# An attention block on one core: each group of value matmuls moved two steps later, directly ahead of a projection slot

## The chip, the core and the metric

The kernel runs on one core of a Trainium2 chip. The metric is the device time of one execution in microseconds (us). A core has a matrix engine (TensorE, PE in the rows), a vector engine (DVE), a scalar engine (ACT), GpSimd (POOL) and a queue engine (SP) that issues DMAs. Each works through its own instructions in order, and semaphores order them between engines. All matmuls write to PSUM, which has 8 banks of 128 x 512 fp32 values.

## The reference

One transformer block over x of 8 batches x 512 rows x 256 features, 16 heads of 16 features, hidden size 1024:

```python
xn = _modulate(_layernorm(x, ln1_w, ln1_b), shift_a, scale_a)
q, k, v = xn @ wq + bq, xn @ wk + bk, xn @ wv + bv      # 16 heads of 16
attn = jax.nn.softmax(jnp.einsum('bhqd,bhkd->bhqk', q, k) / math.sqrt(hd), axis=-1)
out = jnp.einsum('bhqk,bhkd->bhqd', attn, v)
x = x + (out @ wo + bo)
xn = _modulate(_layernorm(x, ln2_w, ln2_b), shift_f, scale_f)
x = x + (gelu(xn @ w1 + b1) @ w2 + b2)
```

## The kernel before

The order of the work is written out by hand. Attention comes first, for all batches, then the MLP for all batches. Attention is cut into **units** of four heads (`G = 4`), four units to a batch, 32 in all. A pipeline step s works on several units at once, and each step has 16 **turns** t. `batch(i)` holds four steps (g = 0 to 3, s = 4i + g); the hardware loop runs it for batches 1 to 6, batches 0 and 7 are written out, and a last call with i = 8 drains the pipeline.

In each turn TensorE makes one tile of scores of unit s (L909, 128 queries x 512 keys, into one of three `scores` banks) and one tile of transposed, shifted scores of unit s - 2 (L924, 128 keys x 512 queries, into one of two `shifted` banks). DVE reduces each scores tile to a row maximum (`neg_max`, L728). ACT turns each shifted tile into `probs` with an exponential (L471). So there are two rings:

- A scores tile waits until the maximum of the tile that last used its bank is taken (three tiles back, with an exception of two tiles back at two places where one batch ends and the next begins).
- The shifted tile of turn t waits until the exponential of turn t - 2 is done.

In even turns the scores tile comes first, in odd ones the shifted tile. The two use different row halves of the array.

Four turns' exponentials (`probs` of four heads for 128 keys, kt = t // 4) feed one **group of value matmuls**, `sum_values` (L897: 4 heads, fp32, each on 32 of the array's columns). The groups kt = 0, 1, 2 of unit s - 2 stand behind turns 6, 10 and 14, and the group kt = 3 of unit s - 3 behind turn 2 of the next step. `probs` has two buffers, kt % 2, so the exponential of turn 0, 4, 8 or 12 waits (semaphore `pv_ok`) for the group that read the same buffer eight turns before. In step s these are, for turns 0, 4, 8, 12: group 2 of unit s - 3, group 3 of unit s - 3, group 0 of unit s - 2, group 1 of unit s - 2.

**Projection slots** (`project`) stand behind turns 0, 4, 8 and 12 of some steps. Per batch: g = 0 has q and k of this batch's second half at turns 8 and 12; g = 1 has two halves of v at 0 and 4 and two transposes of the next batch's input (`turn_x`) at 8 and 12; g = 2 has q and k of the next batch's first half at 8 and 12; g = 3 has `turn_attn` at 0 and 8 and `project_out` at 4 and 12. At turns 0 and 4 of g = 0 and g = 2 there is no projection. ACT takes each result right behind the exponential of the same turn (`take_qk`, `take_v`, `take_x`, `take_attn`).

Behind turn 2 stands `turn_max` (L877), the transpose of the maxima. ACT copies its result (`m_hi`, L479) and then the finished value sums (`take_pv`, L455). Behind turn 8 stands `turn_pv` (L886), the transpose of those sums. The MLP part (L1088, L544, L547) comes behind all of this.

Of the kernel before, what the change touches and what calls it, by code (L numbers as in the profile page):

```python
# [16 lines left out]
def cond_transformer_block(nc, x, cond, ln1_w, ln1_b, ln2_w, ln2_b, wq, bq, wk, bk, wv, bv, wo, bo,  # L17
# [24 lines left out]
    T = S // P  # L42
    C = D // P
    FT = F // P
    G = 4
    UB = N_HEADS // G
    UNITS = B * UB
    TILES = G * T
    LAG = 2
# [9 lines left out]
    with ExitStack() as ctx:  # L59
# [114 lines left out]
        def live(n, end):  # L174

            return not isinstance(n, int) or 0 <= n < end

        def wait(eng, s, value):

            if not isinstance(value, int) or value > 0:  # L180
                eng.wait_ge(s, value)
# [9 lines left out]
        def shifted_ring(i):  # L191

            return shifted if live(i, B) else shifted + scores[0:2]

        def steps(i):

            return UB if live(i, B) else UB - 1
# [45 lines left out]
        def prob_tile(t):  # L243

            kt, e, pair = t // G, t % 2, t % G // 2
            return kt, e, pair, PAIRS * e + pair
# [167 lines left out]
        def _(act):  # L414
# [4 lines left out]
            def take_x(b, c, bank=work):  # L419

                wait(act, x_turned, 2 * b + c + 1)
                wait(act, gain_ok, b + 1)
                act.activation(xm_hi[:, c, :], bank[:, :], ACT.Identity,
                               scale=gain_now[:, 0, c:c + 1]).then_inc(xm_hi_ok, 1)

            def take_qk(b, n, bank=work):

                wait(act, qk_mm, 4 * b + n + 1)
                wait(act, qk_bias_ok, b + 1)
                k = C * (n % 2) + n // 2  # L430

                wait(act, stack_in[0], 192 * (2 * b - 1 + n // 2))
                wait(act, stack_in[1], 192 * (2 * b - 1 + n // 2))
                act.activation((q_lo, k_lo)[n % 2][:, n // 2, :], bank[:, :], ACT.Identity,  # L434
                               bias=qk_bias_now[:, k:k + 1]).then_inc(qk_ok, 1)

            def take_v(b, half):
                wait(act, v_mm, 2 * b + half + 1)
                wait(act, v_ok, T * b)
                act.copy(v_next[:, 2 * half:2 * half + 2, :],  # L440
                         work[:, :].rearrange("p (t d) -> p t d", t=2)).then_inc(v_next_ok, 1)

            def take_attn(b, half):

                wait(act, attn_turned, 2 * b + half + 1)
                wait(act, v_bias_ok, b + 1)
                for c in range(C):
                    last = act.activation(at_hi[:, c, :], work[:, S // 2 * c:S // 2 * (c + 1)], ACT.Identity,
                                          bias=v_bias_now[:, c:c + 1])
                last.then_inc(at_hi_ok, 1)  # L450

            def take_pv(u):
                wait(act, pv_ok, T * (u + 1))
                wait(act, pv_turned, u)
                act.copy(pv_sb[:, :], pv[:, :]).then_inc(pv_sb_ok, 1)  # L455

            def batch(i):
                for g in range(steps(i)):
                    s = UB * i + g
                    for t in range(TILES):  # L460
                        kt, _, _, h = prob_tile(t)
                        if live(s - LAG, UNITS):
                            u = s - LAG
                            wait(act, shifted_ok, TILES * u + t + 1)
                            if t % G == 0:
                                wait(act, pv_ok, T * u + kt - 1)
                                if isinstance(u, int) and u == 0 and kt < 2:
                                    wait(act, mlp_lo_ok, 2)
                                    wait(act, bias_ok, 3)
                            ring = shifted_ring(i)  # L470
                            act.activation(probs[:, kt % 2, h, :], ring[t % len(ring)][:, :], ACT.Exp,  # L471
                                           scale=float(HD) ** -0.5).then_inc(exp_ok, 1)
                        if t == 2 and live(s - 1, UNITS):
                            wait(act, max_turned, s)

                            if live(s - 2, UNITS):
                                wait(act, max_in[g % 2], (16 * (s - 2 + 2 - g % 2)) if isinstance(s, int)
                                     else 64 * i + 16 * (g - g % 2))
                            act.copy(m_hi[:, :], turn[0:TILES, 0:P]).then_inc(m_hi_ok, 1)  # L479
                        if t == 2 and live(s - 3, UNITS):  # L480
                            take_pv(s - 3)

                        if live(i, B):
                            if (g, t) in ((0, 8), (0, 12)):
                                take_qk(i, 2 + ((g, t) == (0, 12)))
                            if (g, t) in ((1, 0), (1, 4)):
                                take_v(i, int((g, t) == (1, 4)))
                        if live(i + 1, B):
                            if (g, t) in ((1, 8), (1, 12)):
                                take_x(i + 1, int((g, t) == (1, 12)))  # L490
                            if (g, t) in ((2, 8), (2, 12)):
                                take_qk(i + 1, int((g, t) == (2, 12)))
                        if live(i - 1, B) and (g, t) in ((3, 0), (3, 8)):
                            take_attn(i - 1, int((g, t) == (3, 8)))
                        if not live(i, B) and (g, t) in ((0, 12), (1, 4)):
                            take_y(0, int(t == 4), 0, work)
# [318 lines left out]
        def _(pe):  # L815
# [73 lines left out]
            def sum_values(u, unit, kt, b):  # L889

                wait(pe, exp_ok, TILES * u + G * kt + G)
                if unit == 0:
                    wait(pe, v_ok, T * b + kt + 1)
                if kt == 0:
                    wait(pe, pv_sb_ok, u)
                for h in range(G):
                    last = pe.matmul(pv[VW * h:VW * h + VW, :], v_ones[:, kt, VH * (G * unit + h):VH * (G * unit + h) + VW],  # L897
                                     probs[:, kt % 2, h, :], start=(kt == 0), stop=(kt == T - 1))
                last.then_inc(pv_ok, 1)
# [27 lines left out]
            def batch(i):  # L927
                for g in range(steps(i)):
                    s = UB * i + g
                    for t in range(TILES):  # L930
                        for score in ((True, False), (False, True))[t % 2]:
                            if score and live(s, UNITS):
                                score_matmul(i, g, t, s)
                            if not score and live(s - LAG, UNITS):
                                shifted_matmul(i, g, t, s - LAG)

                        if isinstance(i, int) and i == 0:
                            if g == 0 and t % 2 == 1:
                                hidden_bias(t // 2)
                            if g == 1 and t >= 12:  # L940
                                keep_warm(2)
                            if (g, t) == (1, TILES - 1):
                                pe.wait_ge(bias_ok, 3)
                            if (g, t) == (1, 0):
                                pe.wait_ge(w_lo_ok, 4)
                        if t % G == 0:
                            project(i, g, t)
                        if not live(i, B) and (g, t) in ((0, 12), (1, 4)):
                            wait(pe, x1_ok, 2 * B - 2)
                            wait(pe, ym_lo_ok, int(t == 4))  # L950
                            turn_y(0, int(t == 4), work)
                        if t == 2 and live(s - 1, UNITS):
                            turn_max(s - 1, (g + 1) % 2)
                        if t == 2 and live(s - 3, UNITS):
                            sum_values(s - 3, (g + 1) % UB, T - 1, i if g == 3 else i - 1)
                        if t in (6, 10, 14) and live(s - LAG, UNITS):
                            sum_values(s - LAG, (g + LAG) % UB, (t - 6) // G, i if g >= LAG else i - 1)
                        if t == TV and live(s - 3, UNITS):
                            turn_pv(s - 3)

# [109 lines left out]
            def turn_y(j, c, bank):  # L1070
# [3 lines left out]
                last.then_inc(x2_turned, 1)  # L1074

            over_batches(pe, batch)


# [82 lines left out]
```

## Time and profile before

| | us |
|---|---|
| median of 3 runs | 753.75 (750.86 to 755.26) |
| the profiled execution, its own time | 751.6 |
| its span, first to last instruction | 749.8 |
| mean granted TensorE clock | 0.961 of full |

Attention takes the span from about 33 us to 552 us, and the MLP the rest. A steady batch of attention takes 61.5 us. In the views a matmul's end is modelled, so the starts are the part to read; a row "x8" merges eight instructions of one form that follow each other, and the number in brackets is idle time ahead of the row with the engine that ended it.

### The profile page before, as it was taken

How to read it: one execution, taken by the hardware profiler on the slowest of the kernel's cores; microseconds unless marked ns; L12 is line 12 of the kernel's file. 1: busy time of each engine (PE TensorE's matmuls, PEld its weight loads, DVE VectorE, ACT ScalarE, POOL GpSimd, SP SyncE). 2: the span in 40 equal slices, each digit the busy share in tenths (PEclk: the TensorE clock that was granted, in tenths of full speed). 3: DMA queues.
4: the chain of work that ended last, by engine and by line, in shares of the span. 5: the costliest groups of instructions: out<-in, count | busy, mean ns of one | idle time of the engine just before them, and what ended most of it. 6: DMA issues, size and time to landing. Idle time of an engine off the chain costs nothing.

```text
span 749.8 us, 14206 instructions
## 1 busy us (share of the span) xinstructions
PE 708.9 (95%) x4320; PEld 441.9 (59%) x4320; DVE 509.4 (68%) x965; ACT 447.0 (60%) x830; POOL 247.7 (33%) x220
## 2 busy tenths in 40 slices
PE   8899989999999999999999999999899999999997
PEld 7766434445454454444544444444358999999996
DVE  4266688888888878888888888778523555355510
ACT  2201677766766776776677777677774545445452
POOL 2741204204123221330421412130033666556653
PEclk9655799999999999999999999999999999999999
DMA  9412331122211221122211222121000000000001
GB/s 309 114 46 54 122 78 45 45 60 62 51 43 48 56 66 44 43 54 63 54 43 46 60 57 51 43 61 27 3 1 1 29 29 0 28 28 28 28 1 57
DMA packets 25144, 38.95 MB, mean 52 GB/s; under 512 B 6646, under 2 KB 10012, under 8 KB 25116
## 3 DMA queue, kind: packets, MB, share of 16 engines
q1 hardware_dynamic: 22876, 32.82, 17.0%
q10 hardware_dynamic: 2240, 5.77, 1.9%
q8 instruction: 16, 0.26, 0.2%
q14 instruction: 12, 0.10, 0.0%
HBM read 8.67 MB, written 4.19 MB: 17 GB/s over the span
## 4 chain that ended last, share of the span: by engine, by line
PE 78%; DVE 10%; issue 4%; ACT 4%; SPq 1%; POOL 1%; DMA 1%; DVEq 1%; ACTq 0%
PE pv L897 13%; PE shifted L924 13%; PE work L824 13%; PE scores L824 12%; PE scores L909 7%; PE shifted L1088 6%; DVE neg_max L728 5%; PE pv L1088 3%; PE scores L1088 3%; ACT probs L471 3%; PE turn L886 2%; DVE xhat L583 2%; PE work L864 1%; PE pv L966 1%; SPq L296 1%
## 5 line engine op out<-in xcount | busy, mean ns | idle before, releaser
L728 DVE TENSOR_REDUCE neg_max<-scores 128x1 f32<-128x512 f32 x512 | 330.1, 680 | 91.7 <-PE scores L909 90.4
L471 ACT ACTIVATE probs<-shifted 128x512 f32<-128x512 f32 x496 | 271.9, 598 | 95.5 <-PE shifted L924 91.9
L924 PE MATMUL shifted<-q_stack,k_stack 50*128 50x512 f32 x496 | 199.4, 465 | 16.7 <-ACT probs L471 15.7
L909 PE MATMUL scores<-k_stack,q_stack 48*128 48x512 f32 x512 | 197.3, 473 | 8.2 <-DVE neg_max L728 4.9
L924 PEld LDWEIGHTS shifted<-q_stack,k_stack 50*128 50x128 f32 x496 | 81.4, 186 | 153.6 <-ACT probs L471 135.0
L897 PE MATMUL pv<-probs,v_ones 128*32 128x512 f32 x1024 | 137.2, 608 | 1.5 <-ACT probs L471 1.5
L407 POOL TENSOR_TENSOR q_stack<-probs,q_stack 128x512 fp32r<-128x512 f32 x64 | 82.8, 1298 | 99.8 <-ACT probs L547 94.7
L544 ACT ACTIVATE q_stack<-scores,b_now 128x512 fp32r<-128x512 f32 x64 | 44.1, 690 | 87.0 <-PE scores L824 86.9
L909 PEld LDWEIGHTS scores<-k_stack,q_stack 48*128 48x128 f32 x512 | 80.5, 192 | 21.9 <-DVE neg_max L728 14.8
L583 DVE TENSOR_SCALAR xhat<-resid,mean_var,rstd 128x256 f32 (+1 forms) x64 | 64.7, 1045 | 24.3 <-POOL rstd L330 24.3
L328 POOL TENSOR_TENSOR rstd<-mean_var,eps 128x4 f32<-128x4 f32 x16 | 3.2, 201 | 165.9 <-DVE mean_var L574 165.9
L357 POOL TENSOR_TENSOR v_ones<-v_next,v_ones 128x256 f32<-128x256 f32 x32 | 20.5, 643 | 100.8 <-PE pv L897 94.7
L1088 PE MATMUL shifted<-w_hi,q_stack 128*128 128x256 f32 x256 | 51.1, 283 | 0.1
L342 POOL TENSOR_TENSOR q_hi<-q_lo,zero 128x512 fp32r<-128x512 f32 x16 | 16.6, 1038 | 94.3 <-ACT q_lo L434 94.0
L547 ACT ACTIVATE probs<-scores,b_now 128x512 f32<-128x512 f32 x64 | 43.6, 682 | 0.0
L1088 PEld LDWEIGHTS shifted<-w_hi,q_stack 128*128 128x128 f32 x256 | 42.0, 191 | 1.9 <-POOL q_stack L407 0.6
L824 PE MATMUL scores<-k_stack,w_hi 128*128 128x512 f32 x128 | 40.7, 399 | 1.6 <-DVE k_stack L783 1.6
L897 PEld LDWEIGHTS pv<-probs,v_ones 128*32 128x32 f32 x1024 | 20.2, 108 | 36.5 <-issue 29.1
L1088 PE MATMUL shifted<-w_lo,q_stack 128*128 128x256 f32 x128 | 36.2, 283 | 0.0
L434 ACT ACTIVATE q_lo<-work,qk_bias_now 128x512 f32<-128x512 f32 x16 | 11.0, 688 | 34.4 <-PE work L824 23.4
L1088 PE MATMUL pv<-w_hi,q_stack 128*128 128x256 f32 x128 | 28.2, 283 | 0.0
L1088 PE MATMUL scores<-w_hi,q_stack 128*128 128x256 f32 x128 | 28.1, 282 | 0.0
(169 smaller groups left out, 1169.5 us busy)
## 6 DMA issues: line engine op xcount, KB each, us to landing
q_stack<-q_hi SPq DMA_DIRECT2D x128, 64.0 KB, 2.3
k_stack<-k_hi SPq DMA_DIRECT2D x128, 64.0 KB, 2.2
q_stack<-q_lo SPq DMA_DIRECT2D x64, 64.0 KB, 2.2
k_stack<-k_lo SPq DMA_DIRECT2D x64, 64.0 KB, 2.2
out_dram<-resid ACTq DMA_DIRECT2D x8, 512.0 KB, 2.6
probs<-in_L_cond_w_dram SPq DMA_DIRECT2D x2, 1024.0 KB, 10.4
resid<-in_x_dram SPq DMA_DIRECT2D x1, 2048.0 KB, 7.8
resid<-in_x_dram SPq DMA_DIRECT2D x1, 1536.0 KB, 16.5
```

The source lines that it names most:

```text
L357: pool.tensor_tensor(rows[:, :, 0:HD], v, one_each, ALU.mult).then_inc(v_ok, 1)
L407: pool.tensor_tensor(h_lo[:, f % HB, :], h_full[:, f % HB, :], h_hi[:, f % HB, :].bitcast(F32), ALU.subtract).then_inc(h_lo_ok, 1)
L471: act.activation(probs[:, kt % 2, h, :], ring[t % len(ring)][:, :], ACT.Exp, scale=float(HD) ** -0.5).then_inc(exp_ok, 1)
L544: act.activation(h_hi[:, f % HB, :], scores[f % 2][:, :], ACT.Gelu, bias=b1_now[:, par, f:f + 1]).then_inc(h_hi_ok, 1)
L547: act.activation(h_full[:, f % HB, :], scores[f % 2][:, :], ACT.Gelu, bias=b1_now[:, par, f:f + 1]).then_inc(h_ok, 1)
L583: last = dve.tensor_scalar(xhat[:, t, :], resid[:, one(b), t, :].rearrange("p b d -> p (b d)"), mean_var[:, t, 0:1], rstd[:, t:t + 1], ALU ...
L728: dve.tensor_reduce(neg_max[:, g % 2, col:col + 1], scores[bank_of(TILES * g + t)][:, :], AX.X, ALU.max, negate=True).then_inc(max_ok, 1)
L824: last = pe.matmul(dst, left[a], right[b], start=(k == 0), stop=(k == n - 1))
L897: last = pe.matmul(pv[VW * h:VW * h + VW, :], v_ones[:, kt, VH * (G * unit + h):VH * (G * unit + h) + VW], probs[:, kt % 2, h, :], start=( ...
L909: pe.matmul(scores[bank_of(n)][:, :], q_stack[rows, g, pair, P * qt:P * qt + P], k_stack[rows, g, pair, :], start=True, stop=True).then_in ...
L924: pe.matmul(ring[t % len(ring)][:, :], k_stack[rows, slot, pair, P * kt:P * kt + P], q_stack[rows, slot, pair, :], start=True, stop=True). ...
L1088: last = pe.matmul(acc, (h_hi, h_lo)[a][:, f % HB, P * t:P * t + P], (w2_hi, w2_lo)[b][:, f, :], start=(f == 0 and n == 0 and t % 2 == 0), ...
```

## The change

The four places of `sum_values` move from behind turns 2, 6, 10 and 14 to behind turns 4, 8, 12 and 16 (which is turn 0 of the next step), ahead of `project` there. On ACT, `take_pv` moves from turn 2 to turn 4. No instruction is added or removed.

```diff
@@ ACT, batch @@
-                        if t == 2 and live(s - 3, UNITS):
+                        if t == G and live(s - 3, UNITS):
                             take_pv(s - 3)
@@ TensorE, batch @@
+                        if t == 0 and live(s - 3, UNITS):
+                            sum_values(s - 3, (g + 1) % UB, T - 2, i if g == 3 else i - 1)
+                        if t == G and live(s - 3, UNITS):
+                            sum_values(s - 3, (g + 1) % UB, T - 1, i if g == 3 else i - 1)
+                        if t in (2 * G, 3 * G) and live(s - LAG, UNITS):
+                            sum_values(s - LAG, (g + LAG) % UB, t // G - 2, i if g >= LAG else i - 1)
                         if t % G == 0:
                             project(i, g, t)
...
-                        if t == 2 and live(s - 3, UNITS):
-                            sum_values(s - 3, (g + 1) % UB, T - 1, i if g == 3 else i - 1)
-                        if t in (6, 10, 14) and live(s - LAG, UNITS):
-                            sum_values(s - LAG, (g + LAG) % UB, (t - 6) // G, i if g >= LAG else i - 1)
```

TensorE's instructions before, in the first step of the last batch, from the group behind turn 2 to the q projection behind turn 8 (`pv` is the bank of the value sums, `work` that of the projection):

```order
L897 MATMUL pv<-probs,v_ones 32x512 x3
L924 MATMUL shifted<-q_stack,k_stack 128x512 [waits exp_ok]
L909 MATMUL scores<-k_stack,q_stack 128x512 [waits max_ok] x2
L924 MATMUL shifted<-q_stack,k_stack 128x512 [waits exp_ok] x2
L909 MATMUL scores<-k_stack,q_stack 128x512 [waits max_ok] x2
L924 MATMUL shifted<-q_stack,k_stack 128x512 [waits exp_ok]
L897 MATMUL pv<-probs,v_ones 32x512 [waits pv_sb_ok,exp_ok]
L897 MATMUL pv<-probs,v_ones 32x512 x3
L924 MATMUL shifted<-q_stack,k_stack 128x512 [waits exp_ok]
L909 MATMUL scores<-k_stack,q_stack 128x512 [waits max_ok] x2
L924 MATMUL shifted<-q_stack,k_stack 128x512 [waits exp_ok]
L824 MATMUL work<-xm_hi,wq_hi 128x512 [waits qk_ok]
```

The same engine and place in the changed kernel, from the group behind turn 4 on:

```order
L897 MATMUL pv<-probs,v_ones 32x512 x3
L924 MATMUL shifted<-q_stack,k_stack 128x512 [waits exp_ok]
L909 MATMUL scores<-k_stack,q_stack 128x512 [waits max_ok] x2
L924 MATMUL shifted<-q_stack,k_stack 128x512 [waits exp_ok] x2
L909 MATMUL scores<-k_stack,q_stack 128x512 [waits max_ok] x2
L924 MATMUL shifted<-q_stack,k_stack 128x512 [waits exp_ok]
L897 MATMUL pv<-probs,v_ones 32x512 [waits pv_sb_ok,exp_ok]
L897 MATMUL pv<-probs,v_ones 32x512 x3
L824 MATMUL work<-xm_hi,wq_hi 128x512 [waits qk_ok]
```

Before, two turns stand between the group and the projection; now none does, and the four turns ahead of the group follow each other.

ACT's instructions before, in the same step, turns 0 to 5:

```order
L471 ACTIVATE probs<-shifted 128x512 [waits pv_ok,shifted_ok]
L471 ACTIVATE probs<-shifted 128x512 [waits shifted_ok] x2
L479 CAST m_hi<-turn 16x128 [waits max_even_in,max_turned]
L455 COPY pv_sb<-pv 128x512 [waits pv_turned,pv_ok]
L471 ACTIVATE probs<-shifted 128x512 [waits shifted_ok]
L471 ACTIVATE probs<-shifted 128x512 [waits pv_ok,shifted_ok]
```

And in the changed kernel:

```order
L471 ACTIVATE probs<-shifted 128x512 [waits pv_ok,shifted_ok]
L471 ACTIVATE probs<-shifted 128x512 [waits shifted_ok] x2
L479 CAST m_hi<-turn 16x128 [waits max_even_in,max_turned]
L471 ACTIVATE probs<-shifted 128x512 [waits shifted_ok]
L471 ACTIVATE probs<-shifted 128x512 [waits pv_ok,shifted_ok]
L455 COPY pv_sb<-pv 128x512 [waits pv_turned,pv_ok]
```

The copy of the value sums has moved behind the exponentials of turns 3 and 4. The waits on `pv_ok` stand at the same exponentials as before; what has moved is the group that they wait for.

## Rows read from the trace of the kernel before

**Rows 1.** The page: span, TensorE's busy time, granted clock in 40 slices.
```profile
span 749.8 us, 14206 instructions
...
PE 708.9 (95%) x4320; PEld 441.9 (59%) x4320; DVE 509.4 (68%) x965; ACT 447.0 (60%) x830; POOL 247.7 (33%) x220
...
PEclk9655799999999999999999999999999999999999
```

**Rows 2.** Waits: engine, line, releaser, us in total, times, longest.
```profile
PEld shifted L924 <- ACT probs L471: 135.0, 185, 1.1
...
DVE neg_max L728 <- PE scores L909: 90.4, 116, 7.5
```

**Rows 3.** Timeline, TensorE, four turns without a lump (start us, us, instruction).
```profile
317.90 1.07 PE L897 MATMUL pv<-probs,v_ones 128*32 128x512 f32 x8
318.90 0.50 PE L924 MATMUL shifted<-q_stack,k_stack 50*128 50x512 f32 x1
...
320.08 0.50 PE L924 MATMUL shifted<-q_stack,k_stack 50*128 50x512 f32 x1 [0.45 <-ACT probs L471]
...
320.57 0.49 PE L924 MATMUL shifted<-q_stack,k_stack 50*128 50x512 f32 x1
320.99 0.28 PE L877 MATMUL turn<-ident,neg_max 128*16 128x128 f32 x1
321.20 1.06 PE L897 MATMUL pv<-probs,v_ones 128*32 128x512 f32 x8
```

**Rows 4.** Timeline, ACT, the same stretch.
```profile
319.44 2.27 ACT L471 ACTIVATE probs<-shifted 128x512 f32<-128x512 f32 x4 [0.83 <-PE shifted L924]
...
322.33 0.59 ACT L455 COPY pv_sb<-pv 128x512 f32<-128x512 f32 x1 [0.50 <-PE pv L897]
322.82 2.28 ACT L471 ACTIVATE probs<-shifted 128x512 f32<-128x512 f32 x4
```

**Rows 5.** Timeline, TensorE, from the q projection to the turns behind k.
```profile
295.03 0.50 PE L824 MATMUL work<-xm_hi,wq_hi 128*128 128x512 f32 x1
295.36 0.40 PE L824 MATMUL work<-xm_lo,wq_hi 128*128 128x512 f32 x1
295.60 0.39 PE L824 MATMUL work<-xm_hi,wq_lo 128*128 128x512 f32 x1
...
297.05 0.50 PE L924 MATMUL shifted<-q_stack,k_stack 50*128 50x512 f32 x1
...
299.39 0.50 PE L824 MATMUL work<-xm_hi,wk_hi 128*128 128x512 f32 x1
...
300.97 0.49 PE L924 MATMUL shifted<-q_stack,k_stack 50*128 50x512 f32 x1
...
301.63 1.07 PE L897 MATMUL pv<-probs,v_ones 128*32 128x512 f32 x8
```

**Rows 6.** Timeline, ACT: behind the k projection, and the copies of `take_attn`.
```profile
301.66 1.07 ACT L471 ACTIVATE probs<-shifted 128x512 f32<-128x512 f32 x2
...
335.38 0.84 ACT L448 ACTIVATE at_hi<-work,v_bias_now 128x256 fp32r<-128x256 f32 x2
```

**Rows 7.** Timeline, TensorE: v, `turn_attn`, and the q projection one batch later.
```profile
303.30 0.39 PE L824 MATMUL work<-wv_hi,xm_hi 128*128 128x256 f32 x1
...
304.93 0.50 PE L924 MATMUL shifted<-q_stack,k_stack 50*128 50x512 f32 x1
...
334.31 0.66 PE L864 MATMUL work<-ident,attn 128*128 128x128 f32 x4
334.90 0.50 PE L924 MATMUL shifted<-q_stack,k_stack 50*128 50x512 f32 x1
...
356.52 0.50 PE L824 MATMUL work<-xm_hi,wq_hi 128*128 128x512 f32 x1
```

**Rows 8.** Timeline, TensorE, the first scores tile of a new batch.
```profile
349.60 0.50 PE L909 MATMUL scores<-k_stack,q_stack 48*128 48x512 f32 x1 [0.34 <-DVE neg_max L728]
```

**Rows 9.** Timeline, DVE, the normalisation for the next batch.
```profile
304.92 1.88 DVE L583 TENSOR_SCALAR xhat<-resid,mean_var,rstd 128x256 f32 x1
```

## The prediction

> **What bounds the kernel now.** I read the page first. TensorE is busy 95% of the span at full granted clock after the start [rows 1], but a busy TensorE is not one at its peak, so I went to the waits. The largest wait that concerns it is that of the shifted tile's weight load for ACT's exponential, 135.0 us in 185 times, and DVE waits 90.4 us for scores tiles [rows 2]. Both rings, then, are at work in both directions. The timeline shows where. A steady batch takes 356.52 - 295.03 = 61.49 us [rows 5, 7].
>
> Call everything on TensorE that is not a scores or shifted tile a **lump**. Now lumps and pairs of turns alternate. Behind the k projection two turns run from 300.97 to 301.63, 0.66 us, with no wait, and then the group of value matmuls starts [rows 5]. That works because the two shifted banks are free by then: ACT emptied them during the lump. So a quarter of a step (four turns) with a projection costs its parts: for the k quarter 1.00 (value group, 317.90 to 318.90 [rows 3]) + 1.58 (k projection, 299.39 to 300.97 [rows 5]) + 2 x 0.66 = 3.90; the trace has 3.91 (299.39 to 303.30 [rows 5, 7]).
>
> Where no projection stands between two groups, four turns run in one stretch, and the trace shows what that costs. TensorE is free at 318.90. It issues two turns at once, but the third shifted tile waits until 320.08, the fourth goes at 320.57, and the next lump starts at 320.99: 2.09 us [rows 3]. ACT explains it [rows 4]: its first exponential starts at 319.44, 0.54 behind the first tile, and a bank comes free 0.64 behind an exponential's start, then another one about 0.49 later. The last tile takes 0.42 more. So a **stretch of four turns** takes x + 1.55, where x is the time from TensorE's restart to the first exponential of the stretch. Without the ring it would take about 1.15 (a lone turn inside a run costs 0.24, from the 0.33 of two turns and the switch below).
>
> **The change, part by part.**
>
> *Switches saved.* The first matmul of a projection takes 0.33 to the next one (295.03 to 295.36), the second 0.24 (295.36 to 295.60) [rows 5]: going from row tiles to the full array costs about 0.1, and I take as much for going back. A group and a projection side by side save one such round trip, 0.19. There are 12 projection slots in a batch; against that `turn_max`, which shared its lump with a group, now stands alone four times. Net 8 x 0.19 = 1.5 us less matmul time per batch. The Trainium skill, TensorEngine Tiling (Array Packing), section Key Properties, says that changing the tiling mode drains TensorE; by that rule alone the change should gain. The trace agrees with the rule in kind. What it makes of the time is the first rival below.
>
> *Where the four turns go.* After the change every quarter is one lump (value group and projection) and one stretch of four turns. The two banks that a lump frees serve two turns, not four. The third and fourth turn wait for ACT, which could not have worked ahead.
>
> *ACT's wait for the group.* The exponential of turns 0, 4, 8 and 12 needs the group that now starts right behind the same turn. ACT goes on 1.13 behind the group's start (320.99 + 0.21 = 321.20, copy at 322.33 [rows 3, 4]). With a projection behind the group this is mostly hidden. With none it isn't: TensorE is free at 1.00, the held exponential runs from 1.13 to 1.68, and x is 0.68.
>
> *take_pv* (0.49 of ACT's time, 322.33 to 322.82 [rows 4]) moves behind turn 4. With a v or output projection there it is hidden; in the two quarters without one x becomes 1.17. Its wait for the group in turn 2, 0.50 [rows 4], goes. `turn_max` waits for nothing new and stands in the time in which TensorE waits anyway, so I cost it at nothing; at most it is 0.3 in each of 4 quarters. SP's queue and POOL get their work later but have whole quarters of slack.
>
> **The sum for a steady batch**, value group 1.00 in each quarter. Projections: q or k 1.58; q with `turn_pv` 2.02 (295.03 to 297.05 [rows 5]); v or output 1.63 (303.30 to 304.93); `turn_attn` or `turn_x` 0.59 (334.31 to 334.90) [rows 7], with `turn_pv` 1.02.
> - No projection, turn 0: 1.00 + 0.68 + 1.55 = 3.23. Turn 4: 1.00 + 1.17 + 1.55 = 3.72.
> - q or k at 8: 1.00 + 2.02 + 2.09 = 5.11. At 12, ACT's copy ahead of the exponential makes x 0.69 (300.97 to 301.66 [rows 5, 6]): 1.00 + 1.58 + 2.24 = 4.82.
> - v at 0 and 4, x 0.58: 4.76 each. DVE is behind there, with normalisations of 1.88 for two [rows 9]: I add 0.45 once.
> - `turn_x` and `turn_attn` at 8: 1.00 + 1.02 + 2.09 = 4.11. `turn_x` at 12: the copy comes behind the held exponential, x 0.74: 3.88. `turn_attn` at 0: two copies, 0.74 together [rows 6], x 0.83: 3.97.
> - Output at 4: 1.00 + 1.63 + 2.09 = 4.72. At 12 the first scores tile of the next batch needs the maximum of two tiles back, with the residual add ahead of it on DVE; now it is issued at 349.60 after a wait [rows 8], some 2.5 behind the restart. With its pair and the switch the stretch is 2.98: 5.61.
>
> Steps g = 0 and g = 2: 3.23 + 3.72 + 5.11 + 4.82 = 16.88 each. g = 1: 4.76 x 2 + 0.45 + 4.11 + 3.88 = 17.96. g = 3: 3.97 + 4.72 + 4.11 + 5.61 = 18.41. Batch: 70.1 against 61.5, so **+8.6 us**. Six such batches: +52. The last batch lacks four slots: I take +8. The first batch has groups in two of its four steps only, one of them partly at the 0.5 clock of the start [rows 1]: +2. The drain has four shifted banks instead of two and loses nothing. The sum is +62. The profiled execution (751.6) would become 813.6; it lies 2.15 under the median, so the median goes from 753.75 to **815**.
>
> **The rivals.**
>
> 1. *The switches decide* (ends faster). If the waits for ACT stayed hidden as they are now, only the saved switches would count: 8 batches x 1.5 = 12 us, 742 us. The point that decides is the stretch of four turns: under 2 x 0.66 = 1.33 the change gains, over it it loses. For it speaks only the 0.1 us at each switch [rows 5]; against it the stretch that took 2.09 with nothing else to wait for [rows 3]. Chance 3%.
>
> 2. *The ring bites only in part.* If ACT came in earlier behind a long lump than now, so that a stretch took 1.7, I would have 0.4 less in some 12 quarters of 8 batches, less 38: 777. Against it, the 0.54 from tile to exponential also holds after lumps with a projection. Chance 5%.
>
> 3. *More is lost.* TensorE waits some 0.9 us of each quarter and far more in all than now. If its granted clock fell to 0.5 for a slot or two per batch, a slot of 2.58 us would cost as much again: +2.6 to +5 per batch, 836 to 855. Also DVE can come late in more places than the two that I counted. Against it, the clock stays at full speed from the fifth slice on [rows 1], through waits like those of rows 3. Chance 10%.
>
> 4. *The change does nothing.* The order of the instructions shows that it does move the groups; the time could only stay if losses and savings were equal, a stretch of 1.33. Chance 2%.
>
> **How the numbers follow.** The forecast has 80%: 815. In it each of some 120 quarters may be off by 0.15 us (the exponential's start after the held wait is known from one kind of place only), which makes 18 us: 797 to 833. With part of rival 3 the upper end becomes 838; 797 stays as the lower. Faster by over 0.5% (about what a measurement of this kernel can tell from no change) 0.03, within 0.5% 0.02, slower by more 0.95.
>
> **What would show it.** In the changed kernel's timeline, stretches of four turns with the third shifted tile near 1.18 and the next group near 2.1 behind the restart; the wait of the shifted weight load for ACT about doubled in total; q and k quarters near 4.8 and 5.1; quarters without projection near 3.2 and 3.7, almost as now; ACT waiting for the value groups at turns 0, 4, 8 and 12; clock at full. A batch under 62 us would make the whole argument wrong; stretches near 2.1 but a batch over 72 us would say that DVE or the clock came in.

## The result and the profile after

The changed kernel takes 849.84 us (844.62 to 854.43) against 752.73 us, the median of four runs of each: ratio 1.128, 95% interval 1.125 to 1.132. The prediction was 815 with a range of 797 to 838. The direction was right and the time outside the range. (The groups moved by two turns, not by two of the 16-turn steps, as the title could be read.)

The page after, in the lines that answer to [rows 1]:

```profile
span 845.2 us, 14212 instructions
...
PE 773.9 (92%) x4320; PEld 472.2 (56%) x4320; DVE 512.4 (61%) x965; ACT 458.9 (54%) x830; POOL 247.8 (29%) x220
...
PEclk8765999989998997999699799989969999999999
```

Two things are to be seen. TensorE has the same 4320 matmuls, but 65 us more of busy time (773.9 against 708.9; the six more instructions of the first line are in none of the engines' counts). Part of that is longer matmuls (a shifted one has 509 ns in the mean against 465), and part is that busy time counts matmuls that overlap only once, so that tiles which start further apart add to it. And the granted clock, full from the sixth slice to the end before, now dips again and again. The waits, against [rows 2]:

```profile
DVE neg_max L728 <- PE scores L909: 174.4, 125, 7.3
ACT probs L471 <- PE pv L897: 141.5, 124, 3.6
PEld shifted L924 <- ACT probs L471: 126.8, 187, 1.0
...
PE shifted L924 <- ACT probs L471: 47.4, 102, 0.6
```

DVE waits 84 us more for scores tiles. ACT has a new largest wait, 141.5 us for the value groups. TensorE's own idle time ahead of shifted tiles is 47.4 us; before it was:

```profile
PE shifted L924 <- ACT probs L471: 15.7, 34, 0.6
```

The wait of the shifted tiles' weight loads, 126.8 us, did not grow; it was 135.0.

The timeline of TensorE, from the group behind turn 12 of step g = 3 into the next batch, shows both halves of the story:

```profile
319.27 1.06 PE L897 MATMUL pv<-probs,v_ones 128*32 128x512 f32 x8
320.26 0.39 PE L824 MATMUL work<-wo_hi,at_hi 128*128 128x256 f32 x1
320.49 0.28 PE L824 MATMUL work<-wo_lo,at_hi 128*128 128x256 f32 x1
320.60 0.28 PE L824 MATMUL work<-wo_hi,at_lo 128*128 128x256 f32 x1
...
321.88 0.50 PE L924 MATMUL shifted<-q_stack,k_stack 50*128 50x512 f32 x1
...
323.07 0.49 PE L924 MATMUL shifted<-q_stack,k_stack 50*128 50x512 f32 x1 [0.45 <-ACT probs L471]
...
324.40 0.50 PE L909 MATMUL scores<-k_stack,q_stack 48*128 48x512 f32 x1 [0.76 <-DVE neg_max L728]
324.51 0.49 PE L924 MATMUL shifted<-q_stack,k_stack 50*128 50x512 f32 x1
324.93 1.19 PE L897 MATMUL pv<-probs,v_ones 128*32 128x512 f32 x8
326.05 0.79 PE L924 MATMUL shifted<-q_stack,k_stack 50*128 50x512 f32 x1
...
329.01 1.93 PE L897 MATMUL pv<-probs,v_ones 128*32 128x512 f32 x8
```

And ACT in the same place:

```profile
320.40 0.60 ACT L471 ACTIVATE probs<-shifted 128x512 f32<-128x512 f32 x1 [0.92 <-PE pv L897]
322.42 1.78 ACT L471 ACTIVATE probs<-shifted 128x512 f32<-128x512 f32 x3 [1.42 <-PE shifted L924]
326.17 1.31 ACT L471 ACTIVATE probs<-shifted 128x512 f32<-128x512 f32 x2 [1.97 <-PE pv L897]
```

Up to 324.93 this is the predicted schedule: the lump, two turns, the third shifted tile 1.19 behind the restart (321.88 to 323.07), ACT held until 1.13 behind the group's start (319.27 to 320.40), the wait for DVE at the first scores tile of the batch, now 0.76, and the group 3.05 behind the restart. From 326.05 on everything on TensorE takes longer, and the next value group takes 1.93 in place of 1.06. The view by windows says why:

```profile
314.00:325.70 11.70, 9.82 (x64) 5.11 (x64) 9.90 (x19) 6.63 (x13) 0.00 (x0) 1.00 0.07 17
325.70:339.40 13.70, 13.51 (x47) 6.27 (x43) 7.02 (x19) 6.22 (x12) 1.22 (x2) 0.50 0.21 50
```

(The third number from the end is the granted clock.) Behind the sparse stretch at the batch boundary TensorE ran at half its clock, 1.2 GHz, for 13.7 us.

A quarter, from its first shifted tile to that of the next, was measured in each steady batch. Where the clock was full it took the same time in every batch, within 0.1 us (for turn 0 of g = 0 that was one batch only):

| step, quarters at turns 0, 4, 8, 12 | before | predicted | measured at full clock |
|---|---|---|---|
| g = 0 | 3.24, 3.26, 4.36, 3.91 | 3.23, 3.72, 5.11, 4.82 | 3.39, 3.74, 5.11, 4.83 |
| g = 1 | 5.23, 4.05, 3.36, 3.63 | 5.21, 4.76, 4.11, 3.88 | 5.41, 4.77, 4.12, 3.85 |
| g = 2 | 3.30, 3.18, 4.36, 3.91 | 3.23, 3.72, 5.11, 4.82 | 3.39, 3.73, 5.12, 4.84 |
| g = 3 | 3.29, 4.01, 3.36, 5.07 | 3.97, 4.72, 4.11, 5.61 | 3.98, 4.71, 4.12, 5.67 |
| batch | 61.5 | 70.1 | 70.8 |

At half clock a q quarter took up to 7.77 in place of 5.11. Batch 1, the one looped batch without a fall of the clock, took 70.85 us; batches 2 to 6 took 74.4 to 75.3.

### The profile page after: what moved, and what is told of

Same layout as the page of the kernel before. It is cut to its first block, busy times and chain, and to the rows that moved or that the text cites. A ratio compares the mean times of both kernels' runs of the same rounds, so it can differ in the third digit from the quotient of the medians.

```text
span 845.2 us, 14212 instructions
## 1 busy us (share of the span) xinstructions
PE 773.9 (92%) x4320; PEld 472.2 (56%) x4320; DVE 512.4 (61%) x965; ACT 458.9 (54%) x830; POOL 247.8 (29%) x220
## 4 chain that ended last, share of the span: by engine, by line
PE 76%; ACT 9%; DVE 6%; issue 5%; SPq 1%; POOL 1%; DMA 1%; DVEq 0%; ACTq 0%
PE pv L897 16%; PE shifted L924 14%; PE work L824 12%; PE scores L824 10%; ACT probs L471 7%; PE scores L909 6%; PE shifted L1090 5%; DVE neg_max L728 3%; PE pv L1090 3%; PE scores L1090 3%; DVE xhat L583 2%; PE turn L886 2%; PE work L843 1%; PE work L864 1%; ACT pv_sb L455 1%
## 5 line engine op out<-in xcount | busy, mean ns | idle before, releaser
L471 ACT ACTIVATE probs<-shifted 128x512 f32<-128x512 f32 x496 | 283.6, 598 | 182.8 <-PE pv L897 141.5
L924 PE MATMUL shifted<-q_stack,k_stack 50*128 50x512 f32 x496 | 235.7, 509 | 50.9 <-ACT probs L471 47.4
L909 PE MATMUL scores<-k_stack,q_stack 48*128 48x512 f32 x512 | 202.1, 488 | 9.2 <-DVE neg_max L728 6.2
L924 PEld LDWEIGHTS shifted<-q_stack,k_stack 50*128 50x128 f32 x496 | 92.0, 196 | 178.3 <-ACT probs L471 126.8
L897 PE MATMUL pv<-probs,v_ones 128*32 128x512 f32 x1024 | 152.6, 671 | 0.7 <-ACT probs L471 0.6
L909 PEld LDWEIGHTS scores<-k_stack,q_stack 48*128 48x128 f32 x512 | 83.8, 201 | 20.4 <-DVE neg_max L728 13.0
```

The costliest lines, as they stand in the source:

```text
L909: pe.matmul(scores[bank_of(n)][:, :], q_stack[rows, g, pair, P * qt:P * qt + P], k_stack[rows, g, pair, :], start=True, stop=True).then_in ...
L924: pe.matmul(ring[t % len(ring)][:, :], k_stack[rows, slot, pair, P * kt:P * kt + P], q_stack[rows, slot, pair, :], start=True, stop=True). ...
```

## The experiments

**First, the clock at the batch boundary.** Fillers in the changed kernel:

```diff
+                        if g == 3 and t >= 14:
+                            wait(pe, attn_ok, s - 2)
+                            keep_warm(1 if t == 14 else 3)
```

> The changed kernel with small filler matmuls (128x128 on the identity, into a part of a bank that nobody reads then) in step g = 3: one behind turn 14, three behind turn 15, where TensorE waits anyway. In the changed kernel the granted clock falls to half at nearly every batch boundary (mean 0.919), right behind that stretch. Theory: the sparse stretch at the batch boundary is what the clock answers to, and the half clock is the part of the loss that the prediction missed. Then the clock stays full there, a batch takes 71 us instead of 75, and the time is 815 to 825. Rival: the whole kernel has become too sparse and the clock falls in another place: 840 to 860, mean clock below 0.93.

Measured: 832.3 us, ratio 1.103 (1.095 to 1.110). The clock no longer fell at any batch boundary. It still fell five times for 3.4 us elsewhere in the attention, too briefly to show in the page's row of slices:

```profile
PEclk8765999999999999999999999999999999999999
```

So the first theory held for its place, but it isn't the only place; the time lies between the two expectations. The fillers are extra work, and the kernel is 17.5 us faster with them.

**The wait for DVE at the first tile of a batch:**

```diff
-            return {TILES * UB - 2: 0, TILES * UB - 1: 2}.get(n, n % 3)
+            return {TILES * UB - 3: 2, TILES * UB - 2: 1, TILES * UB - 1: 2}.get(n, n % 3)
```

> The changed kernel with the irregular places of the ring of scores banks moved one turn forward (the tiles that need the maximum of two tiles back are turns 13 and 15 of step g = 3, not 14 and the next turn 0). Theory: the wait of 0.75 us for DVE at the first tile of a batch goes, the quarter behind the output projection takes 4.7 to 4.9 us instead of 5.67, and if that wait is what made the stretch sparse enough for the clock to fall, the clock mostly stays full: 808 to 818. If the wait goes but the clock still falls at the boundary: 838 to 846.

Measured: 829.88 us, ratio 1.100 (1.094 to 1.106). The quarter went from 5.67 to 5.07, not to 4.8, so less of the quarter hung on the banks than I had expected. The steady batches' boundaries kept the full clock, except the one into the last steps. Here too the clock fell in other places, among them behind turn 8 of g = 0. Both expectations missed: the boundaries of the steady batches were mended and the rest was not.

**Both, with other fillers.** The banks moved, fillers behind turns 14 (one) and 15 (two) of g = 3, and two ahead of each `turn_max`:

```diff
                 wait(pe, attn_ok, u - 2)
+                keep_warm(2)
                 pe.transpose(turn[0:TILES, 0:P], neg_max[:, slot, :], ident[:, :]).then_inc(max_turned, 1)
```

> The changed kernel with both remedies: the irregular banks one turn forward, and filler matmuls behind turns 14 (one) and 15 (two) of step g = 3 and two ahead of each transpose of the maxima. Theory: at full clock the changed kernel's quarters sum to 70.8 us per batch; the banks take 0.6 off, the fillers add 0.2 to 0.4 in four quarters: 818 to 826 with the clock at 0.96. Rival (the clock falls anyway elsewhere, since every stretch is sparse): 828 to 840.

Measured: 831.63 us, ratio 1.103 (1.099 to 1.108): the rival's number. The fillers at `turn_max` were not free (quarters at turn 0 of g = 0 and g = 2 went from 3.39 to 3.73), nor were those at the boundary, now that the banks had shortened the wait there (5.42 against 5.07 without fillers). And the clock still fell, each time about at turn 8 of g = 0 or g = 2, behind the two quarters without a projection. That told where the remaining sparse place was.

**Fillers there.** The changed kernel with the fillers of the first experiment, and:

```diff
+                        if g in (0, 2) and t == 6 and live(s - 3, UNITS) and live(i, B):
+                            keep_warm(2, work)
```

> The changed kernel with fillers at the batch boundary as in the first fill kernel, and two more fillers behind turn 6 of the steps g = 0 and g = 2, where that kernel's clock still fell and TensorE waits for ACT anyway (into the projection bank, free there). Theory: the falls left are at the end of the quarters without a projection; with them gone the clock is full through attention and the time is what the changed kernel's quarters sum to at full clock, 70.8 us per batch: 818 to 825. Rival (the clock falls elsewhere): 828 to 840.

Measured: 826.16 us, ratio 1.097 (1.095 to 1.100), 1.2 over the expected range. The page's clock row, and the fillers of a turn 6 (four instructions) with the turns behind them:

```profile
PEclk7755899999999999999999999999999999999999
```
```profile
329.90 0.71 PE L838 MATMUL work<-ident 128*128 128x128 f32 x4
330.54 0.50 PE L924 MATMUL shifted<-q_stack,k_stack 50*128 50x512 f32 x1
```

Behind the start the clock was full through the attention but for one dip of 3.4 us, at v in turn 4 of g = 1 of one batch. The fillers end in time for the shifted tile at 330.54, and every quarter of the steady batches had the changed kernel's length at full clock: there the fillers cost nothing. This is the changed kernel without its clock loss, and 23.7 us faster. What keeps it over 825 is the start: the half clock of the start lasted until 89.9 us (83.6 before), and its first looped batch began at 111.4 in place of 103.6. About 0.9 us of this stands at the fillers themselves: the last quarter of batch 0 took 4.40, and 3.46 in the changed kernel. The rest has no explanation here, and it need not be the kernel's: the kernel with ACT's copy alone moved (below) has the same work up to its first shifted tile as the kernel before, and reached it at 78.3 in its profiled execution against 74.6.

**One turn instead of two.** The kernel before with the value groups behind turns 3, 7, 11 and 15, ACT's copy at 4. No lumps lie side by side:

```diff
-                        if t == 2 and live(s - 3, UNITS):
+                        if t == 3 and live(s - 3, UNITS):
...
-                        if t in (6, 10, 14) and live(s - LAG, UNITS):
-                            sum_values(s - LAG, (g + LAG) % UB, (t - 6) // G, i if g >= LAG else i - 1)
+                        if t in (7, 11, 15) and live(s - LAG, UNITS):
+                            sum_values(s - LAG, (g + LAG) % UB, (t - 7) // G, i if g >= LAG else i - 1)
```

> The value groups one turn later than before instead of two (behind turns 3, 7, 11, 15), so that no two lumps lie side by side and all switches between row tiles and full array stay; ACT's copy at turn 4. The stretches between lumps have one and three turns. Theory (the length of a stretch against two shifted banks is the cost, not that lumps lie side by side): the three-turn stretch waits for ACT at its third tile, about 1.6 us, the single turn 0.4, 2.0 together against 1.33: nearly as much as the changed kernel loses, 800 to 830. Rival (side by side is the cost): 750 to 765.

Measured: 817.19 us, ratio 1.084 (1.079 to 1.089). The clock fell four times for 3.4 us; a batch without a fall took 69.6, against 70.8 in the changed kernel and 61.5 in the one before. This decides between the two readings of the change. Its quarters are those of the changed kernel (output at 4: 4.74 against 4.71; k at 12: 4.85 against 4.84), but for the two that DVE sets, v at 0 (5.07 for 5.41) and output at 12 (4.75 for 5.67). TensorE's timeline, step g = 3:

```profile
240.94 0.50 PE L924 MATMUL shifted<-q_stack,k_stack 50*128 50x512 f32 x1
...
242.12 0.49 PE L924 MATMUL shifted<-q_stack,k_stack 50*128 50x512 f32 x1 [0.45 <-ACT probs L471]
...
242.62 1.06 PE L897 MATMUL pv<-probs,v_ones 128*32 128x512 f32 x8
243.62 0.50 PE L909 MATMUL scores<-k_stack,q_stack 48*128 48x512 f32 x1
243.62 0.50 PE L924 MATMUL shifted<-q_stack,k_stack 50*128 50x512 f32 x1
244.05 0.39 PE L824 MATMUL work<-wo_hi,at_hi 128*128 128x256 f32 x1
```

The three-turn stretch takes 1.68 (240.94 to 242.62), the single turn 0.43. Their sum, 2.11, is what four turns take in a stretch. The third turn behind a lump is the one that costs, with the lumps side by side or a turn apart. A ring with a third shifted bank, which would be the direct test, was not run: the eight banks of PSUM are all in use (three scores, two shifted, `pv`, `work`, `turn`).

**ACT's length.** Every exponential over half its columns (the other half of the probabilities is left out), in the changed kernel and in the one before:

```diff
-                            act.activation(probs[:, kt % 2, h, :], ring[t % len(ring)][:, :], ACT.Exp,
+                            act.activation(probs[:, kt % 2, h, 0:S // 2], ring[t % len(ring)][:, 0:S // 2], ACT.Exp,
```

> The changed kernel with every exponential over 256 of its 512 columns; the other half of the probabilities is left out. Theory (two shifted banks, so that the third and fourth turn of a stretch wait for ACT): an exponential costs about 0.34 instead of 0.55, the third tile comes 0.2 and the fourth 0.4 us earlier, 16 quarters of a batch each lose 0.4: at least 50 us less than the changed kernel, 770 to 800, the clock perhaps full again. Rival (TensorE itself, its switches or the wait for the value group set the time): less than 20 us gained.

> The kernel before with the same half exponentials (the other half of the probabilities is left out). Theory: two-turn stretches don't wait for ACT, so only the four quarters of a batch without a projection gain, and DVE holds them: 738 to 748. Rival (ACT's length matters as much in both): 50 us less, about 700.

Measured: 802.59 us in the changed kernel (ratio to the kernel before 1.066, 1.061 to 1.071), 744.14 us in the one before (0.988, 0.985 to 0.992). The same shortening, from 598 to 384 ns, is worth 47 us in the one and 9 us in the other. The rows by line, first of the changed kernel, then of the one before:

```profile
L471 ACT ACTIVATE probs<-shifted 128x256 f32<-128x256 f32 x496 | 179.6, 384 | 225.3 <-PE pv L897 156.7 <-PE shifted L924 64.4 <-PE scores L924 1.1
```
```profile
L471 ACT ACTIVATE probs<-shifted 128x256 f32<-128x256 f32 x496 | 173.6, 385 | 149.6 <-PE shifted L924 147.1 <-PE scores L924 0.3
```

So ACT's latency between two shifted tiles is on the path in the changed kernel, though ACT is busy only 54% of its span. The clock has a part in the 47 us; at full clock a batch is 4.5 us shorter in the changed kernel (the sum of its quarters, 66.3 against 70.8) and 1.1 in the one before (60.4 against 61.5). Thirteen quarters gained 0.28 to 0.51, not 0.4 throughout; `turn_x` at 12 gained 0.1, and of the two that DVE sets, output at 12 gained nothing and v at 0 lost 0.27 (5.68 for 5.41). The clock still fell (mean 0.932), so the result is just over the expected range.

**The wait for the group.** The changed kernel with the group behind the projection: the two blocks of code change places.

```diff
+                        if t % G == 0:
+                            project(i, g, t)
                         if t == 0 and live(s - 3, UNITS):
                             sum_values(s - 3, (g + 1) % UB, T - 2, i if g == 3 else i - 1)
...
-                        if t % G == 0:
-                            project(i, g, t)
```

> The changed kernel with the value group directly behind the projection instead of directly ahead of it. Theory: the exponential of turns 0, 4, 8, 12 is held until the group ends, now the end of the lump, and ACT's copy of the projection queues behind it; the first exponential of the stretch starts at 1.3 instead of 0.6 behind the restart, 0.5 us more in each of 12 quarters: 875 to 905. Rival (the wait for the group doesn't matter, only the side-by-side lumps): within 1% of the changed kernel, 842 to 858.

Measured: 923.29 us, ratio 1.225 (1.217 to 1.232), beyond the expected range. ACT's timeline behind the k projection:

```profile
207.93 0.60 ACT L471 ACTIVATE probs<-shifted 128x512 f32<-128x512 f32 x1 [2.49 <-PE pv L897]
208.42 0.68 ACT L434 ACTIVATE k_lo<-work,qk_bias_now 128x512 f32<-128x512 f32 x1
208.99 1.79 ACT L471 ACTIVATE probs<-shifted 128x512 f32<-128x512 f32 x3
```

TensorE restarted at 207.79:

```profile
207.79 0.50 PE L924 MATMUL shifted<-q_stack,k_stack 50*128 50x512 f32 x1
```

So the held exponential and the copy push the stretch's own first one to 1.20 behind it; the quarter takes 5.34 in place of 4.83 at full clock, as expected, and v at turn 4 takes 5.85 in place of 4.77, more than expected; v at turn 0 takes less, 5.29 for 5.41. Summed over the sixteen quarters at full clock a batch is 5.6 us longer. That makes some 45 us of the 73; the rest goes with the clock, 0.872 in the mean, lower than in any other kernel. The order inside the lump matters, and ahead of the projection is the better of the two.

**The parts of the change.** In the kernel before, only the groups next to turns 0 and 4 of g = 0 and g = 2 moved (slots without a projection; two of them in each of these steps), with ACT's copy; then only the other twelve. Both use one helper that places a group by slot:

```diff
+                        if t % G == 0 and (g, t) in ((0, 0), (0, 4), (2, 0), (2, 4)):
+                            value_group(i, g, t, s)
...
+                        if t % G == 2:
+                            gn, tn = (g + (t == 14)) % UB, (t + 2) % TILES
+                            if (gn, tn) not in ((0, 0), (0, 4), (2, 0), (2, 4)):
+                                value_group(i + 1 if (g, t) == (3, 14) else i, gn, tn, s + 1 if t == 14 else s)
```

> The kernel before with only the groups next to turns 0 and 4 of the steps g = 0 and 2 moved (the slots without a projection), ACT's copy with them. Theory: no pair of two-turn stretches is merged inside a projection quarter except that behind g = 1 and g = 3, turn 12; about 2 us per batch: 762 to 774. Rival (most of the loss is here): over 790.

> The kernel before with only the twelve groups per batch moved that meet a projection. Theory: the ring makes most of the loss here, 0.8 us per quarter, 6 us per batch: 795 to 805 at full clock, up to 830 where the clock falls. Rival (side by side is harmless and the loss is in the other slots): under 765.

Measured: the four without a projection 802.96 us (ratio 1.060, 1.054 to 1.066), the twelve with one 815.82 us (1.085, 1.079 to 1.091). The twelve cost 62 us with the clock nearly full, and their quarters are those of the changed kernel, but for turn 12 of g = 1 (4.01 for 3.85). The four cost 49 us, where I expected 10 to 20. The timeline of that kernel at a batch boundary and its clock row:

```profile
512.18 0.49 PE L924 MATMUL shifted<-q_stack,k_stack 50*128 50x512 f32 x1 [0.43 <-ACT probs L471]
512.26 0.49 PE L909 MATMUL scores<-k_stack,q_stack 48*128 48x512 f32 x1
513.60 0.47 PE L909 MATMUL scores<-k_stack,q_stack 48*128 48x512 f32 x1 [0.85 <-DVE neg_max L728]
513.73 0.55 PE L924 MATMUL shifted<-q_stack,k_stack 50*128 50x512 f32 x1
514.21 1.94 PE L897 MATMUL pv<-probs,v_ones 128*32 128x512 f32 x8
```
```profile
PEclk8655969988997887999799699889989999999999
```

The schedule alone costs an estimated 1.6 us per batch: at full clock g = 2 takes 3.39, 4.18 and 4.36 for 3.30, 3.18 and 4.36, and the quarter ahead of it 0.47 less; g = 0 was never seen at full clock there and is taken to grow as much, while the quarter ahead of it stayed at 5.05. The rest is the clock, which fell at every batch boundary: moving the group out of turn 14 had made the last four turns of g = 3 a stretch with nothing in between. At full clock the two parts nearly add up to the whole: 1.6 and 7.3 us per batch (61.5 to 68.8) for 9.3 (61.5 to 70.8). The measured costs add up to more than the whole, 111 us for 97, so the surplus lies in the clock's part.

**ACT's copy alone.**

```diff
-                        if t == 2 and live(s - 3, UNITS):
+                        if t == G and live(s - 3, UNITS):
                             take_pv(s - 3)
```

> The kernel before with only ACT's copy of the value sums moved from turn 2 to turn 4. Theory: ACT no longer waits for the group in turn 2, which shortens four-turn stretches by 0.1 to 0.2 us and nothing else: 749 to 752. Rival (the copy's late place is part of the loss): 756 to 765.

Measured: 754.59 us, ratio 1.001 (0.998 to 1.003): nothing. I had expected a small gain; turn 4 of g = 2 even went from 3.18 to 3.24. By itself the copy's place costs nothing; in the changed kernel, where it stands in the two quarters at turn 4 without a projection, it was not tested alone.

**A version slightly faster than both.** TensorE's wait for DVE at the first tile of a batch stands in the kernel before too [rows 8]. The moved banks of the second experiment, put into it:

> The kernel before with the irregular places of the ring of scores banks moved one turn forward (turns 13 and 15 of step g = 3, each behind a lump, in place of 14 and the next turn 0). Theory: the wait of 0.34 us for DVE at the first tile of a batch goes, and some of the wait behind it: 0.5 us in each of 7 batches, 747 to 751. Rival (DVE is late there anyway): no change, 751 to 755.

Measured: 749.67 us, ratio 0.995 (0.993 to 0.997). The quarter at turn 12 of g = 3 takes 4.46 instead of 5.07, and a batch 60.9 instead of 61.5. It is a small gain, about 3 us, and the only kernel of this study faster than the one before with nothing left out.

## Why the prediction missed

By parts of the span, measured from the first shifted tiles of the batches (the last column is the changed kernel with the fillers that keep the clock):

| | predicted | changed kernel | with fillers |
|---|---|---|---|
| start and first batch | +2 | +0.3 | +7.8 |
| six looped batches | +52 | +77.1 | +57.2 |
| last batch | +8 | +11.6 | +9.7 |
| drain and MLP | 0 | +6.4 | +1.2 |
| sum | +62 | +95.4 | +75.9 |

- **The ring and the stretch** (x + 1.55, two banks for four turns): right, and shown three ways, by the quarters, by the one-turn kernel, and by the half exponentials. Thirteen of the sixteen quarters came within 0.06 us of their numbers. The three that didn't are the two at turn 0 without a projection (3.39 for 3.23), where `turn_max`, which I had costed at nothing, does delay the stretch, and v at turn 0 (5.41 for 5.21), where DVE is further behind. In g = 2 the third shifted tile starts right behind `turn_max`, 1.43 behind the restart:

```profile
288.74 0.50 PE L924 MATMUL shifted<-q_stack,k_stack 50*128 50x512 f32 x1
...
289.96 0.28 PE L877 MATMUL turn<-ident,neg_max 128*16 128x128 f32 x1
290.17 0.50 PE L924 MATMUL shifted<-q_stack,k_stack 50*128 50x512 f32 x1
```

- **ACT's wait for the group** and **take_pv**: right in size. The wait is the largest that ACT has, and the quarters at turn 4 with the copy in them came at 3.73 and 3.74 for 3.72.
- **The switches saved**: wrong, though the sum used none of it. I took a group and a projection side by side to save a switch between row tiles and the full array. But the group is in column tiles, so the switch into the full array stays. The first matmul of the output projection right behind a group takes 0.23 to the next one, and that one 0.11 (320.26, 320.49, 320.60 above). Before, behind two turns, the same two intervals of the v projection [rows 7] were 0.22 and 0.12:

```profile
303.52 0.28 PE L824 MATMUL work<-wv_lo,xm_hi 128*128 128x256 f32 x1
303.64 0.28 PE L824 MATMUL work<-wv_hi,xm_lo 128*128 128x256 f32 x1
```

The group and the output projection take 0.99 and 1.62 side by side, as they did apart, and the one-turn kernel has the same projection quarters within 0.04 us where DVE doesn't set them. By the Trainium skill, TensorEngine Tiling (Array Packing), section Key Properties, a change of the tiling mode drains TensorE; the trace agrees, with the same 0.1 us at the projection's first matmul, behind a group as behind turns.
- **The clock** is the step that failed. The sum was made at full clock throughout (the clock's loss was a term put at nothing), and against the third rival I held that "the clock stays at full speed from the fifth slice on [rows 1], through waits like those of rows 3" (by the row it is full from the sixth slice on). That argument carried over a clock from a kernel in which such waits are rarer (34 waits of a shifted matmul for ACT, 102 in the changed one). The changed kernel has a boundary with two waits in one stretch of 3.05 us, and its clock fell at each of the seven boundaries from batch 1 on, for 6.8 to 13.7 us. At the quarters' full-clock lengths the six batches would have cost 55.6 us instead of 77.1, the last one 9.7 instead of 11.6, the drain and MLP 1.2 instead of 6.4 (both as with the fillers): 28.6 us are the clock's. I had priced that rival at 836 to 855, and the time came out in there, but I gave it 10% and let the range end at 838.
- At full clock the parts sum to +67 against the +62 predicted. Over by 3.6 are the six batches (mostly the three quarters named), by 1.7 the last batch and by 1.2 the drain with the MLP; the first batch is 1.7 under.
- **The signs** that I named: the stretches, the quarters without a projection, ACT's waits and a batch over 72 us as a sign of DVE or the clock came as said. "The wait of the shifted weight load for ACT about doubled" did not: it fell from 135.0 to 126.8 us. TensorE's idle time in front of the shifted matmul, 15.7 to 47.4, is the one that grew.

Shown: that the clock falls behind the boundary stretch and behind the quarters without a projection, and that filler matmuls in those waits keep it but for one fall of 3.4 us. Open: what exactly TensorE must do to keep its clock, and why the start of some executions runs at half clock for longer.

## What to carry to other kernels

Lumps on a pipelined engine are not only overhead: they are the time in which its consumers empty the rings. In this kernel a ring of two buffers covers two tiles behind each lump, so two small lumps with two tiles behind each are far cheaper than one large lump with four tiles behind it (about 9 us of a 61.5 us batch), even though the work is the same. And when a change makes TensorE wait more, sum it at full clock and again with the densest wait followed by a stretch at half clock; here the time came out in the range of that second sum.

## What the runs showed of the hardware

- TensorE's granted clock fell to half behind a stretch of 3.05 us in which it ran only half-row matmuls, with waits of 0.45 and 0.76 us between them and no longer one, and stayed there for 6.8 to 13.7 us. How long it stayed differed within one execution, and falls of 3.4 us behind quarters without a projection, or at v in turn 4 of g = 1, came in some batches and not in others, though the quarters ahead were alike.
- Four extra 128x128 matmuls at each batch boundary, and two in each of two other waits per batch, cost no quarter of the steady batches any time, and that kernel was 23.7 us faster. The same kind of filler cost time where the wait was shorter: 0.35 us at the boundary with the banks moved, and 0.34 ahead of `turn_max`.
- A scores and a shifted tile on the two row halves run at once, so a whole turn costs TensorE 0.33 us. In the boundary stretch of 3.05 us the four turns account for 1.33; more than half of it is waiting, while the view shows 1.21 us as idle and the busy share of the whole span is 92%.
